# Rows gathered for the experts: turned by VectorE from a DRAM copy, not by TensorE

## The edit

After block 4 the gathered rows no longer go to TensorE. SyncE stores them to one half of a DRAM scratch (`x_rows`), and loads them back in four bands of 32 partitions, so that band b holds the columns 128b to 128b+127 of all 128 rows, in four groups of 32 rows. VectorE then turns 32x32 squares in one instruction into `xt_f`, from which ScalarE and VectorE make the two words. The columns of a k-tile are now others than before, so the host lays out `w1` to match, and the rows of blocks 0 to 4, which TensorE still turns, are first put in that order by a ScalarE copy. The gather runs four blocks ahead in place of two, the store three, the load two. ScalarE scales the result rows in place of GpSimd; VectorE splits the two pieces of weights in one instruction of 2048 columns, and does the gate bias before the lo word of the hidden rows.

```diff
...
         raw = sb("raw", [P, WCOLS])
         w_hi = [sb("w_hi_even", [P, WCOLS], F32R), None]
         w_lo = [sb("w_lo_even", [P, WCOLS], F32R), None]
         bias = sb("bias", [P, 2, 3 * H])
 
-        xg = sb("xg", [P, H], F32R)
-        xg_second = sb("xg_second", [P, H], F32R)
-        xg_third = sb("xg_third", [P, H], F32R)
+        xg = sb("xg", [P, H])
+        xs = sb("xs", [P, H])
+        early_rows = ExitStack()
+        xg_second = sb("xg_second", [P, H], F32, early_rows)
+        xg_third = sb("xg_third", [P, H], F32, early_rows)
+        early_rows.close()
+        xt_f = sb("xt_f", [P, KT, P])
+        y_last = sb("y_last", [P, H])
         xt_hi = sb("xt_hi", [P, KT, P], F32R)
         xt_lo = sb("xt_lo", [P, KT, P], F32R)
...
@@ -266,7 +282,11 @@
 
 
 
-        def over_experts(eng, block, alone=None):
+        def last_of(eng, e):
+
+            return eng.snap(eng.value_load(last_block[0:1, e], min_val=0, max_val=MAXB - EARLY) + EARLY)
+
+        def over_experts(eng, block, alone=None, pairs_to=E - 1):
             def more(e, parity, share, start, end):
...
@@ -385,32 +405,58 @@
 
             sp.wait_ge(list_late, DMA * PAIRS * 2)
             sp.dma_start(lists[:, 0:CAP, :], list_rows.rearrange("(p c) w -> p c w", p=P)).then_inc(list_in, DMA)
-            sp.wait_ge(table_ready, 1)
-
-            def expert_loads(e, parity, last_prev):
-
-                sp.wait_ge(y_ready, last_prev + 2)
-                load_bias(e + 1, 1 - parity)
-
-            def raw_loads(e):
-                for k in range(LOADS):
-
+
+            def reload(e, parts):
+
+                for k in parts:
                     sp.wait_ge(hi_ready, NPW * (e + 1) + (k + 1) * PER_LOAD)
+                    sp.sem_inc(sp_gate, 1)
                     sp.wait_ge(lo_ready, NPW * (e + 1) + (k + 1) * PER_LOAD)
+                    sp.sem_inc(sp_gate, 1)
                     load_raw(e + 2, [k])
 
-            raw_loads(0)
-            with sp.Fori(1, E - 3, 2) as e:
-                for k, parity in ((0, 1), (1, 0)):
+            def half_of(g):
+
+                return x_rows[bass.ds(g % 2, 1)].squeeze(0)
+
+            def store_rows(g):
+
+                sp.wait_ge(fetched, DMA * (g - 4))
+                sp.sem_inc(sp_gate, 1)
+                if not isinstance(g, int):
+                    sp.wait_ge(rows_loaded, BANDS * DMA * (g - 6))
                     sp.sem_inc(sp_gate, 1)
-                    before = sp.value_load(last_block[0:1, bass.ds(e + k - 1, 1)], min_val=0, max_val=MAXB)
-                    expert_loads(e + k, parity, before)
-                    raw_loads(e + k)
-            for e in range(E - 3, E - 1):
-                before = sp.value_load(last_block[0:1, e - 1:e], min_val=0, max_val=MAXB)
-                expert_loads(e, e % 2, before)
-                if e + 2 < E:
-                    raw_loads(e)
+                sp.dma_start(half_of(g), xg[:]).then_inc(stored, DMA)
+
+            def load_rows(g):
+
+                sp.wait_ge(stored, DMA * (g - 4))
+                sp.sem_inc(sp_gate, 1)
+                wait_past(sp, squares_ready, g - 5)
+                sp.sem_inc(sp_gate, 1)
+                for b in range(BANDS):
+                    sp.dma_start(xs[b * BAND:(b + 1) * BAND, :].rearrange("p (s f) -> p s f", s=BANDS),
+                                 half_of(g).rearrange("(s p) (b f) -> b p s f", s=BANDS, b=BANDS)[b]
+                                 ).then_inc(rows_loaded, DMA)
+
+            def block(e, parity, g, before, first, share):
+                store_rows(g + 3)
+                load_rows(g + 2)
+                if first and not (isinstance(e, int) and e == E - 1):
+                    sp.wait_ge(y_ready, before + 1)
+                    sp.sem_inc(sp_gate, 1)
+                    load_bias(e + 1, 1 - parity)
+                alone(e, parity, share, before)
+
+            def alone(e, parity, share, start):
+                if share < 3 and not (isinstance(e, int) and e + 2 >= E):
+                    reload(e, range(share * SHARE, (share + 1) * SHARE))
+
+            reload(0, range(LOADS))
+            store_rows(5)
+            load_rows(5)
+            store_rows(6)
+            over_experts(sp, block, alone, E - 3)
 
         @block_.gpsimd
         def _(pool):
...
+                if isinstance(g, int) and g == 5:
+                    pool.wait_ge(straight_ready, 4)
+                wait_past(pool, fetched, DMA * (g - 5))
+                wait_past(pool, stored, DMA * (g - 5))
                 pool.sem_inc(pool_gate, 1)
                 pool.tensor_copy(gather_idx[:], lists[:, bass.ds(c, 1), 0]).then_inc(pool_own, 1)
-                pool.wait_ge(xt_mm, 4 if isinstance(g, int) and g == 5 else g)
                 pool.wait_ge(pool_own, g + 1)
                 pool.sem_inc(pool_gate, 1)
                 pool.indirect_dma_start(
-                    out=xg[:].bitcast(F32), out_offset=None, in_=t_rows,
-                    in_offset=bass.IndirectOffsetOnAxis(ap=gather_idx[:], axis=0)).then_inc(gathered, DMA)
-
-            def add_rows(n, listed=None):
-
-                if listed is None:
-                    listed = lists[:, bass.ds(column(n), 1), :].squeeze(1)
-                wait_past(pool, yo_ready, n)
-                pool.tensor_copy(add_gate[:], listed[:, 1:2]).then_inc(gate_set, 1)
-                wait_past(pool, added, DMA * n)
+                    out=xg[:], out_offset=None, in_=t_rows,
+                    in_offset=bass.IndirectOffsetOnAxis(ap=gather_idx[:], axis=0)).then_inc(fetched, DMA)
+
+            def add_rows(n, listed):
+
+                wait_past(pool, added, DMA * (n - 1))
                 pool.sem_inc(pool_gate, 1)
                 pool.tensor_copy(add_idx[:], listed[:, 0:1]).then_inc(index_set, 1)
-                pool.wait_ge(gate_set, n + 1)
-                pool.wait_ge(y_ready, n + 1)
-                pool.sem_inc(pool_gate, 1)
-                pool.tensor_scalar(y_out[:], y_sb[:], add_gate[:, 0:1], None, ALU.mult).then_inc(yo_ready, 1)
-                pool.wait_ge(index_set, n + 1)
-                pool.wait_ge(yo_ready, n + 1)
+                pool.wait_ge(index_set, n)
+                pool.wait_ge(yo_ready, n)
                 pool.sem_inc(pool_gate, 1)
                 pool.indirect_dma_start(
                     out=out, out_offset=bass.IndirectOffsetOnAxis(ap=add_idx[:], axis=0),
...
             pool.wait_ge(table_ready, 1)
 
             def block(e, parity, g, before, first, share):
-                add_rows(before)
-                gather(g + 2)
+                gather(g + 4)
+                add_rows(g, listed_of(g))
 
             gather(5)
-            add_rows(2)
+            add_rows(2, lists[:, 1, :])
+            gather(6)
+            add_rows(3, lists[:, BPE, :])
+            gather(7)
             last = over_experts(pool, block)
-            final = lists[:, bass.ds(column(last + 1), 1), :].squeeze(1)
-            pool.tensor_copy(last_gate[:], final[:, 1:2]).then_inc(last_set, 1)
-            pool.tensor_copy(last_idx[:], final[:, 0:1]).then_inc(last_set, 1)
-            add_rows(last)
-            pool.wait_ge(last_set, 2)
+            pool.tensor_copy(last_idx[:], listed_of(last + 1)[:, 0:1]).then_inc(last_set, 1)
+            pool.wait_ge(last_set, 1)
             pool.wait_ge(yl_ready, 1)
             pool.indirect_dma_start(
                 out=out, out_offset=bass.IndirectOffsetOnAxis(ap=last_idx[:], axis=0),
                 in_=y_last[:], in_offset=None, compute_op=ALU.add).then_inc(added, DMA)
...
+            def straight_rows(g):
+
+                if g in (1, 4):
+                    act.wait_ge(second_in, DMA * (1 if g == 1 else 2))
+                elif g == 2:
+                    act.wait_ge(third_in, DMA)
+                else:
+                    act.wait_ge(gathered, DMA * {0: 1, 3: 2}[g])
+                wait_past(act, xt_mm, g)
+                act.activation(xe[:].rearrange("p (k b f) -> p k b f", k=KT, b=BANDS),
+                               rows_of(g)[:].rearrange("p (b k f) -> p k b f", k=KT, b=BANDS), ACT.Copy
+                               ).then_inc(straight_ready, 1)
 
             roots(0)
...
 
             def rows_turned(g):
-                act.wait_ge(xt_mm, g + 1)
+                if isinstance(g, int):
+                    act.wait_ge(xt_mm, g + 1)
+                else:
+                    act.wait_ge(squares_ready, g - 4)
                 wait_past(act, b_mm, g)
-                act.activation(xt_hi[:].rearrange("p k t -> p (k t)"), ps_x[:], ACT.Copy).then_inc(xt_hi_ready, 1)
+                act.activation(xt_hi[:].rearrange("p k t -> p (k t)"), turned_of(g), ACT.Copy).then_inc(xt_hi_ready, 1)
+
+            def column(n):
+
+                return act.value_load(block_col[0:1, bass.ds(n, 1)], min_val=0, max_val=CAP + 2)
+
+            def scale_rows(n, listed):
+                wait_past(act, added, DMA * (n - 1))
+                act.wait_ge(y_ready, n)
```

(159 more changed lines are left out.)

## What the kernel has to compute

```python
# x, ctx: [8, 256, 512] f32, 16 experts, the best 4 of each of 2048 tokens
x = x + tanh(g_xattn) * xattn(layernorm(x), ctx, ctx)   # sigmoid scores, per batch
t = rms_norm(layernorm(x)) * norm_w
vals, idx = top_k(t @ gate_w.T + gate_b, 4)
G = scatter(softmax(vals), idx)                         # [tokens, 16]
h = einsum('mh,eoh->emo', t, w1) + b1
a = min(h[..., ::2], 7);  b = clip(h[..., 1::2], -7, 7)
act = a * sigmoid(1.702 * a) * (b + 1)
y = einsum('emi,edi->emd', act, w2) + b2
ffn = layernorm(x) + einsum('me,emd->md', G, y)
x = x + tanh(g_ffn) * ffn
```

## Baseline

| what | value |
|---|---|
| median of three runs | 871.18 us |
| the profiled execution, its span | 865.07 us, 863.3 us |
| TensorE matmuls busy | 827.6 us, 96% of the span; all of the time from 260 to 800 us |
| VectorE, ScalarE, GpSimd busy | 584.2 us (68%), 318.9 us (37%), 511.1 us (59%) |
| VectorE, ScalarE busy from 300 to 400 us | 71.93 us, 33.42 us of 100 |
| granted TensorE clock, mean | 0.99 of full speed; 1.00 from 260 to 800 us |
| DMA queues from 400 to 600 us, share of 16 engines | 31.8% software (gathers, adds), 30.7% hardware (SyncE) |
| issue to landing, 512 KB transfers of SyncE | 3.6 us (base rows out), 4.9 us (raw weights, normed rows out) |
| chain that ended last | TensorE 73%: 68% products, 5% turns |

### Profiler output for the unedited kernel

One profiled execution on the slowest core, in us unless ns is written; L12 is line 12 of the kernel. 1 busy time (PEld: TensorE's weight loads), 2 busy tenths in 40 slices (PEclk: granted clock), 3 DMA queues, 4 the chain that ended last, 5 costly groups with the idle time before them and its releaser, 6 DMA issues.

```text
span 863.3 us, 14638 instructions
## 1 busy us (share of the span) xinstructions
PE 827.6 (96%) x3832; PEld 637.2 (74%) x3833; DVE 584.2 (68%) x1138; ACT 318.9 (37%) x461; POOL 511.1 (59%) x533
## 2 busy tenths in 40 slices
PE   5999999789899999999999999999999999999994
PEld 2555546667688888888888888888888888888883
DVE  4567677585678768577777877676766768585652
ACT  4466656421343333233424433241422423332111
POOL 0033546663676667666667666575665757576563
PEclk9999999899999999999999999999999999999998
DMA  6644776416677657456657757374553747443323
GB/s 200 239 148 141 233 258 198 123 27 194 158 185 204 154 143 202 99 144 158 183 124 216 204 143 200 74 212 86 148 141 73 210 74 208 96 97 51 71 50 49
DMA packets 51221, 127.77 MB, mean 148 GB/s; under 512 B 8256, under 2 KB 12352, under 8 KB 51200
## 3 DMA queue, kind: packets, MB, share of 16 engines
q1 hardware_dynamic: 32048, 87.35, 30.2%
q0 software_dynamic: 19152, 40.19, 26.0%
HBM read 96.25 MB, written 31.26 MB: 148 GB/s over the span
## 4 chain that ended last, share of the span: by engine, by line
PE 73%; DMA 0%; POOL 0%; issue 0%; ACT 0%; DVE 0%; POOLq 0%
PE bank L1184 68%; PE bank L1160 5%; DMA xg<-t_rows,gather_idx 0%; PE bank L1220 0%; POOL out_rows L528 0%; ACT y_last L695 0%; DVE y_sb L941 0%; POOLq L274 0%; POOLq L293 0%; POOLq L534 0%; POOLq L531 0%; POOLq L533 0%; POOLq L527 0%
## 5 line engine op out<-in xcount | busy, mean ns | idle before, releaser
L642 ACT ACTIVATE ht_hi<-bank 128x512 fp32r<-128x512 f32 x75 | 44.9, 599 | 351.5 <-PE bank L1160 351.5
L484 POOL TENSOR_SCALAR y_out<-y_sb,add_gate 128x512 f32<-128x512 f32 x75 | 162.1, 2161 | 19.0 <-DVE y_sb L941 17.3
L488 POOL DMA_INDIRECT out_rows<-y_out,add_idx x75 | 122.8, 1638 | 64.6 <-issue 40.5
L468 POOL DMA_INDIRECT xg<-t_rows,gather_idx x72 | 86.0, 1195 | 76.1 <-issue 41.1
L1184 PE MATMUL bank<-w_hi_even,xt_hi 128*128 128x512 f32 x312 | 125.7, 403 | 2.0 <-DVE xt_lo L928 2.0
L435 POOL DMA_INDIRECT list_rows<-entry,place x64 | 65.0, 1015 | 99.8 <-DVE place L847 82.2
L1184 PE MATMUL bank<-w_hi_even,xt_lo 128*128 128x512 f32 x312 | 122.7, 393 | 0.0
L1184 PE MATMUL bank<-w_lo_even,xt_hi 128*128 128x512 f32 x312 | 121.9, 391 | 0.0
L934 DVE TENSOR_TENSOR ht_lo<-bank,ht_hi 128x512 fp32r<-128x512 f32 x75 | 51.9, 691 | 99.1 <-ACT ht_hi L642 99.0
L1184 PE MATMUL bank<-w_hi_odd,xt_hi 128*128 128x512 f32 x288 | 115.5, 401 | 1.0 <-DVE xt_lo L928 1.0
L1184 PE MATMUL bank<-w_hi_odd,xt_lo 128*128 128x512 f32 x288 | 113.0, 392 | 0.0
(11 more groups left out here) (166 smaller groups left out, 1674.4 us busy)
## 6 DMA issues: line engine op xcount, KB each, us to landing
raw<-in_w SPq DMA_DIRECT2D x96, 512.0 KB, 4.9
bias<-in_b SPq DMA_DIRECT2D x16, 768.0 KB, 4.6
k_sb<-in_ctx SPq DMA_DIRECT2D x8, 512.0 KB, 3.9
v_sb<-in_ctx_t SPq DMA_DIRECT2D x8, 512.0 KB, 4.0
t_rows<-t_sb SPq DMA_DIRECT2D x8, 512.0 KB, 4.9
out_rows<-base SPq DMA_DIRECT2D x8, 512.0 KB, 3.6
x_sb<-in_x SPq DMA_DIRECT2D x7, 512.0 KB, 4.1
t_rows<-zeros SPq DMA_DIRECT2D x1, 2048.0 KB, 9.4
```

Of the source, the lines that this page charges most:

```text
L468: pool.indirect_dma_start(out=xg[:].bitcast(F32), out_offset=None, in_=t_rows, in_offset=bass.IndirectOffsetOnAxis(ap=gather_idx[:], axis= ...
L484: pool.tensor_scalar(y_out[:], y_sb[:], add_gate[:, 0:1], None, ALU.mult).then_inc(yo_ready, 1)
L488: pool.indirect_dma_start(out=out, out_offset=bass.IndirectOffsetOnAxis(ap=add_idx[:], axis=0), in_=y_out[:], in_offset=None, compute_op=A ...
L642: act.activation(ht_hi[:].rearrange("p k t -> p (k t)"), ps_h[:], ACT.Copy).then_inc(ht_hi_ready, 1)
```

## On the chip

New time over old: 1.0621, so slower.

The changed kernel takes 923.04 us in the median of 10 runs (916.47 to 925.62), beside 869.24 us of the kernel before (864.35 to 873.46). The ratio is 1.0621, with a 95% interval of 1.0589 to 1.0654: it is 6.2% slower. The execution that was profiled took 910.27 us, a short one; the one of before took 865.07 us. So the traces explain 45.2 us, and the medians differ by 53.8 us.

What follows compares the result with a forecast made beforehand. TensorE bounded the old kernel; the gather-store ring was expected to bind the changed one. 71 x 0.1 = 7 us plus some 3 us at the start made 871 + 10, about 881 us, between 848 and 920.

Steps and rivals of the forecast that it cites:

- this ring: Through the one buffer of gathered rows: gather, store, only then the next gather; expected to bind; slower by over 1%: 0.45.
- the length of the ring: Time per round of gather and store through one buffer: mean about 9.1 us, making each block 0.1 us longer, 7 us over 71.
- the gather: GpSimd's fetch of rows into the single buffer, taken at 3.6 us to landing, with a remark that every landing grows.
- the cost of weights at the store: In SyncE's queue, the store of gathered rows stands behind two 512 KB pieces of weights that VectorE's joined pass frees together.
- The store: 256 KB of gathered rows written to DRAM, put at some 3 to 4 us from the landings of 512 KB transfers.
- the index cast: Step ahead of each gather, put at 0.75 us, followed by a gap of 0.86 us.
- the sum: Index cast, gap, gather to landing and store added up: 8.2 to 9.2 us beside a block of 8.70.
- The DMA load: DMA engines over 200 us: from 32.25 MB at 62% busy to about 44 MB at an estimated 80 to 85%.
- The start: Early blocks: some 3 us more, from two more trips of the fifth block's rows and early turns awaiting a ScalarE copy.
- What it gives back: TensorE's turn of gathered rows, 0.29 us, removed from about 71 blocks: 20.6 us, so a block could fall to 8.70 us.
- VectorE had room: VectorE's added 128x512 pass, an estimated 0.7 us, fits in its 0.93 us idle ahead of its second bias pass.
- ScalarE had time for the scaling: ScalarE takes over the scaling of result rows; it is busy for a third of the stage, so that fits.

## Looking back

### Why the prediction was wrong

The main cause: the changed kernel has one buffer for gathered rows, and GpSimd may gather into it again only when SyncE's store of it has landed. In its profile gathers and these stores are 59% of the chain that ended last, where TensorE was 73% before, and the mean block grew from 8.99 to 9.46 us. With a second buffer and nothing else changed but the waits that go with it, the mean block was 8.79 us and the kernel took 859.81 us in place of 923.04, 1.1% less than the kernel before.

- The direction and the mechanism were forecast: slower, because of this ring. The time was not. The prediction said 881 us with 920 as its upper bound, and the median was 923.04.
- The step that failed is the length of the ring, put at a mean of 9.1 us. It was 9.46 us over the 60 blocks from the 11th on, which is 28.5 us where 7 had been counted in all.
- The term in it that was mis-sized is the gather. It was taken at the 3.6 us of the kernel before, with only a remark that landings grow; its median was 5.4 us from 400 to 600 us. The prediction looked for the cost of weights at the store, which it placed behind them in the queue. But SyncE, in order, waits for the gather before it stores, and the weights go out behind the store, at the moment of the next gather. With all reloads left out the gather took 3.4 us, the same 60 blocks took 28.6 us less, and the kernel 880.94 us in its one run.
- The length of a round follows what is issued beside its gather, as the 52 rounds of the changed kernel from 301 to 795 us show. With no weights beside it (19 rounds) the gather lands in 3.2 to 3.5 us, and the mean round is 9.0 us: for these the forecast of 9.1 us held. With two pieces of weights (22 rounds) it lands in 4.3 to 6.2 us, and the mean round is 9.4 us. With the 768 KB of biases besides (11 rounds) it lands in 5.5 to 7.7 us, and the mean round is 10.6 us. These 11 make about two thirds of what the 52 rounds take beyond 9.0 us each, and the prediction does not mention the biases. The biases do it only together with the weights: in the run with the weights left out and the biases kept, rounds with biases took 8.9 us.
- The store partly pays the gather back. Its median was 2.05 us behind gathers with weights and 3.8 us in the rounds without, where the prediction had 3 to 4 us. Two smaller terms cancelled by luck: the index cast was put at 0.75 us and took 0.18, and the sum has nothing for the way from the gather's landing to the store's issue and from the store's landing to the cast, 0.4 and 0.2 us in one round of the middle.
- The DMA load was put at an estimated 80 to 85%, with 44 MB, and was 74%, with 42.33 MB, from 400 to 600 us, because fewer blocks fell into that time: with the second buffer it was 82%, with 45.46 MB. The load as an average was no better than a hint, for that busier kernel was the faster one: what counted was which transfer stood beside the gather.
- The start was put at 3 us and cost 15.2 us up to the 11th block. From the fourth to the 11th block went 66.3 us before and 76.1 us in the changed kernel, but 67.2 us with a second buffer for gathered rows: that part is the ring again. From the first to the fourth went 32.8 us before, 39.6 us in the changed kernel, 39.5 us with the second buffer and 35.6 us without reloads. The changed kernel starts to reload weights without waiting for the block table, and the gather for the fourth block landed in 7.02 us in the midst of it; ScalarE waited 4.9 us for it, and 1.4 us with the reloads left out. TensorE's granted clock from 180 to 200 us was 0.74 of full speed, where it was 1.00 before and 0.91 without reloads; how much of the loss is the clock stays open.
- What it gives back was undersized too. A turn by TensorE was taken at the 0.29 us that the chain shows; a block that waits for nothing went from 8.99 to 8.56 us, so the turn costs about 0.43 us: besides its 0.29 us, the 36 matmuls of a block take 8.27 us in the chain without it and 5.55 + 2.85 = 8.40 us with it. Over 71 blocks that is some 30 us, not 20.6.
- VectorE had room, as forecast: its turn took 706 ns against an estimated 0.7 us, and TensorE waited only 2.8 us from 300 to 860 us for words made from it. The Trainium skill, page "VectorE: DVE Perf Modes", section "The three transpose paths", says that VectorE turns 32x32 blocks only; that is why the rows have to go through DRAM in bands, and it is this trip through a single buffer that costs, not the turn: with a second buffer the trip is still made.
- ScalarE had time for the scaling, too, but not in its order. Its scaling waits for the add before, and the copy of hidden rows stands behind it: 283.9 us of waiting from 300 to 860 us. With a second buffer for the scaled rows it was 2.5 us, and the kernel took 922.42 us, as without it: that wait passed the ring's delay on and was not its source.

### What to carry to other kernels

A buffer that is filled by one DMA and emptied by another closes a ring of two landings and two issues; compare that ring with the period of the bound engine, and give it a second buffer where it is not well below. Size each landing by the transfers that will be issued beside it, not by its median in the old kernel: an in-order queue that waits for this landing sends all that it held back at the next one. And where the bound engine waits for one thing, a wait two engines away may be the source; double each buffer by itself to find which.

### What the runs showed of the hardware that was not expected

- From 300 to 800 us of the changed kernel a 256 KB gather by indices landed in 3.2 to 3.5 us with only bands of rows ahead of it. With two 512 KB pieces of weights issued on SyncE's queue from 1.5 us before it to 1.3 us after, it took 4.3 to 6.2 us, and 5.5 to 7.7 us where 768 KB of biases had gone out there as well.
- A 256 KB store to DRAM landed in 2.0 to 2.8 us when an indirect add of 256 KB had been issued 3.5 us or more ahead of it. With the add 1.5 to 2.1 us ahead it took 3.6 to 4.3 us in all rounds but one of 2.4 us. In the run without reloads it took 2.0 to 2.4 us with the add at most 1.4 us ahead. No run changed the add alone.
- Four 128x128 transposes amid matmuls of 512 columns cost about 0.43 us of TensorE's time, where the chain gives them 0.29 us.
